# Edge states of a two-stage vision block: where ScalarE makes a chunk's exponentials

## The diff under test

Only the order of ScalarE's program in this stage changes. The function that made a chunk's exponentials, waited for its scans and stored its states is cut in two. The exponentials of chunk n now stand before the experts that run beside it (those of block n + 1), and the store of its states stays behind them. The instructions and their semaphores are the same.

```diff
-            def states_of(i, s):
+            def exps_of(i, s):
                 act.wait_ge(dx_ready, 2 * i + s + 1)
                 nc.scalar.activation(ex[:], dx[:], ACT.Exp)
                 nc.scalar.activation(weight[:], dx[:, 1], ACT.Exp).then_inc(ex_ready, 1)
+
+            def states_of(i, s):
                 act.wait_ge(st_ready, 2 * i + s + 1)
                 act.dma_start(res_c[2 * i + s], st[:, s]).then_inc(stored[s], 16)
 
             experts_of(0, 0)
             with act.Fori(0, TURNS - 1) as i:
+                exps_of(i, 0)
                 experts_of(i, 1)
                 states_of(i, 0)
+                exps_of(i, 1)
                 experts_of(i + 1, 0)
                 states_of(i, 1)
+            exps_of(TURNS - 1, 0)
             experts_of(TURNS - 1, 1)
-            for s in range(2):
-                states_of(TURNS - 1, s)
+            states_of(TURNS - 1, 0)
+            exps_of(TURNS - 1, 1)
+            states_of(TURNS - 1, 1)
```

## The program it belongs to

```python
# per edge, sorted by destination (524,288 edges, 4 heads, 4 experts)
e     = leaky_relu(a_src[src] + a_dst[dst], 0.2)
e_max = segment_max(e, dst)
ee    = exp(e - e_max[dst])
denom = segment_sum(ee, dst)
agg   = segment_sum(h[src] * ee, dst) / denom
# per token (32,768 tokens), for each of 4 experts
hh    = gelu(x @ W1[ei] + b1[ei], approximate=False)
y_ei  = hh @ W2[ei] + b2[ei]
```

## Where the time went without the edit

| | us |
|---|---|
| median of 3 runs | 10286.14 |
| lowest and highest run | 10280.94 and 10291.95 |
| the profiled execution's own time | 10283.93 |
| span of the profile | 10281.6 |
| TensorE busy | 8044.6 (78%) |
| VectorE busy | 5917.8 (58%) |
| GpSimd busy | 5067.1 (49%) |
| ScalarE busy | 2193.2 (21%) |

### Its profile

One profiled execution on the slowest core, in us unless ns is written; L12 is line 12 of the kernel. 1 busy time (PEld: TensorE's weight loads), 2 busy tenths in 40 slices (PEclk: granted clock), 3 DMA queues, 4 the chain that ended last, 5 costly groups with the idle time before them and its releaser, 6 DMA issues. The chain is left out here.

```text
span 10281.6 us, 110292 instructions
## 1 busy us (share of the span) xinstructions
PE 8044.6 (78%) x35999; PEld 4411.9 (43%) x36319; DVE 5917.8 (58%) x11198; ACT 2193.2 (21%) x4106; POOL 5067.1 (49%) x4689
## 2 busy tenths in 40 slices
PE   6888888879954888848788888878887888888445
PEld 5656665556742444423333333333333333333211
DVE  5666666556669878744444444444444444444478
ACT  3444444323311222211111111111111111111000
POOL 2333333300013355357666666666666666666453
PEclk9898888889977999979899989999998999999777
DMA  2000000022110223241111111111111111111455
GB/s 91 35 28 33 25 24 25 23 80 65 57 66 25 51 53 57 39 78 32 42 34 34 39 37 34 34 42 34 34 35 41 34 34 39 37 34 34 76 174 186
DMA packets 402808, 506.71 MB, mean 49 GB/s; under 512 B 240341, under 2 KB 317966, under 8 KB 380050
## 3 DMA queue, kind: packets, MB, share of 16 engines
q1 hardware_dynamic: 224658, 260.43, 9.3%
q0 software_dynamic: 145536, 69.81, 5.9%
q10 hardware_dynamic: 32256, 171.98, 4.1%
HBM read 241.79 MB, written 263.86 MB: 49 GB/s over the span
## 5 line engine op out<-in xcount | busy, mean ns | idle before, releaser
L1743 POOL DMA_INDIRECT e_row<-rows_dram,e_idx x3520 | 3350.0, 952 | 1654.5 <-issue 1062.6
L1645 PE MATMUL e_found<-e_pieces,e_hot 128*128 128x512 bf16 x13504 | 3124.2, 389 | 27.5 <-issue 14.0
L1645 PEld LDWEIGHTS e_found<-e_pieces,e_hot 128*128 128x128 bf16 x13824 | 1391.8, 101 | 1599.6 <-issue 166.0
L1801 DVE TENSOR_TENSOR e_prod<-e_found,e_pick 128x512 f32<-128x512 f32 x576 | 397.5, 690 | 1320.4 <-PE e_found L1645 1315.0
L1704 ACT ACTIVATE e_hid<-e_bank,e_b 128x512 f32<-128x512 f32 x512 | 351.6, 687 | 3442.7 <-PE e_bank L1658 3436.9
L1631 PE MATMUL e_spread<-keep_ident,e_code 128*128 128x128 f32 x1156 | 248.7, 299 | 959.9 <-DVE e_hot L1775 844.6
L1841 DVE TENSOR_TENSOR e_msg<-e_row,e_ex 128x1024 f32<-128x1024 f32 x64 | 78.2, 1222 | 1182.1 <-ACT e_weight L1715 1182.1
L387 POOL COPY a_xc<-a_xp 128x1573 f32<-128x1573 f32 x104 | 411.5, 3960 | 672.9 <-PE a_bank L441 560.7
L1775 DVE TENSOR_TENSOR e_hot<-e_spread,e_lows 128x1024 bf16<-128x1024 f32 x578 | 701.6, 1214 | 40.7 <-PE e_spread L1631 40.7
L1631 PEld LDWEIGHTS e_spread<-keep_ident,e_code 128*128 128x128 f32 x1156 | 227.4, 204 | 1086.5 <-DVE e_hot L1775 896.8
L1053 POOL DMA_INDIRECT c_yt<-yb_dram,keep_slots x256 | 384.5, 1502 | 580.3 <-DVE c_yg L1273 501.0
(11 more groups left out here) (375 smaller groups left out, 11874.2 us busy)
## 6 DMA issues: line engine op xcount, KB each, us to landing
ys_dram<-e_y ACTq DMA_DIRECT2D x64, 1024.0 KB, 3.9
f_ye<-ys_dram SPq DMA_DIRECT2D x64, 1024.0 KB, 4.8
e_row<-rows_dram,e_idx POOLq DMA_INDIRECT x3520
res_dram<-e_st ACTq DMA_DIRECT2D x64, 768.0 KB, 3.3
xb_dram<-a_taps SPq DMA_DIRECT2D x4, 5120.0 KB, 31.1
b_tok<-xb_dram SPq DMA_DIRECT2D x80, 256.0 KB, 2.6
yb_dram<-b_y ACTq DMA_DIRECT2D x80, 256.0 KB, 2.0
x_dram<-a_xs SPq DMA_DIRECT2D x9, 2048.0 KB, 6.3
```

The source lines that it names most:

```text
L1645: mm = nc.tensor.matmul(found[k % 2][:].rearrange("p s c -> p (s c)"), hot[:, k % 2, g], pieces[:, q, g].rearrange("p s c -> p (s c)"), st ...
L1743: nc.gpsimd.indirect_dma_start(row[:, s, u], None, rows, bass.IndirectOffsetOnAxis(ap=idx[:, s, u:u + 1], axis=0)).then_inc(gath[s], 16)
L1801: nc.vector.tensor_tensor(prod[:, k % 2], found[k % 2][:], pick[:, j].unsqueeze(2).broadcast_to([P, HS, HF]), ALU.mult).then_inc(masked, 1)
```

## Expected

GpSimd's gathers, 68.9 us a chunk, were to bind: the last message product would start near 9016 instead of 9658.6, taking 642 us from 10286, to 9644, put at 9650 for occasional slow gathers. Range 9615 to 9740 us.

## Timing with the edit

The edit saved 6.2% of the run time.

The kernel with the change takes 9651.94 us (median of 8 runs, 9648.64 to 9661.55); the kernel before, run beside it, 10289.14 us (8 runs). The ratio is 0.9383, with a 95% interval from 0.9373 to 0.9394: 637 us less. The profiled execution took 9653.45 us, its span is 9651.1 us.

A forecast was written before the change was run, and what follows sets the result against it.

The forecast's parts named there:

- The main cause: VectorE's message product waited 18.93 us for ScalarE's late exponentials, leaving TensorE idle 13.70 us; a chunk took 78.2 us.
- The limit of the gain: GpSimd's gather queue: 55 gathers a chunk at 1.254 us, 68.9 us, a floor that a faster TensorE loop cannot lower.
- The end of the stage: Gathers unbroken from 4595.4 to near 9008, last message product about 8 us later, near 9016, instead of 9658.6.
- the sum itself: Whole kernel: the last message product's earlier start takes 642 us from 10286, giving 9644 us.
- the 6 us added for slow gathers: GpSimd: a little allowed for occasional slow gathers, lifting the forecast from 9644 to 9650 us.
- One term: TensorE, ScalarE, VectorE loop after the change: 49.5 us up to `dx`, 3.6 loads and exponentials, 14.1 experts; 67.2 us.
- the two loops: The TensorE, ScalarE, VectorE loop at 67.2 us a chunk and GpSimd's gathers at 68.9, said to lie within 2 us.
- the upward room of the range: Slowing of experts or look-ups by more than 2 us a chunk would add 63 times the excess; range top 9740.
- The way to slower: TensorE without its long pause gets the lower clock in part of the stage: about 10,500 us; chance of slower 0.02.
- three look-ups of 10.2 us: TensorE at the lower clock: three look-ups a chunk double from 5.1 to 10.2 us, making the chunk about 82 us.

## Afterwards

### Why the prediction was right

**The main cause.** Before the change ScalarE made a chunk's exponentials only after the GELU work of the next chunk, and VectorE waited for them, 1182 us in 64 chunks. TensorE needed a one-hot that stood behind that wait in VectorE's program and idled 13.7 us a chunk. It then restarted slowly: from 7017.7 to 7022 us the granted clock was 0.50 of full speed, and 23 matmuls of a look-up took 6.86 us instead of 5.13 (timeline of the kernel before):

```profile
7018.76 6.86 PE L1645 MATMUL e_found<-e_pieces,e_hot 128*128 128x512 bf16 x23 [0.22 <-issue]
...
7031.29 5.13 PE L1645 MATMUL e_found<-e_pieces,e_hot 128*128 128x512 bf16 x23
```

The change takes the wait away: the chunk falls from 78.2 to 68.4 us on the mean, and the kernel from 10289.14 to 9651.94 us. With ScalarE's old order kept and VectorE's wait alone taken away, at the price of the wrong chunk's exponentials, the kernel took 9799.92 us. Its distance to the changed one, 148.0 us, is 149.5 us of longer gathers, and these come with the place of the exponentials, which lay in the on-chip buffer there instead of an accumulation bank: the changed kernel with that place alone altered took 9853.55 us, its gathers 200.6 us longer. With the change for every second chunk only, TensorE paused once per late chunk, 31 times, and the kernel took 9776.81 us.

**The limit of the gain was right.** The prediction held that GpSimd's gathers, 55 a chunk at 1.254 us, would bind at 68.9 us a chunk once TensorE's pause was gone, and that they would run without a break. They do, and once GpSimd's first lead is used up a chunk takes 68.8 us. With 48 of the 55 gathers the changed kernel fell to 9287.95 us and 62.5 us a chunk, while the same cut left the kernel before at 10288.76 us. The gathers bind only after the change.

**The end of the stage was right within 15 us.** It was put at 9016 us for the last message product, and came at 9030.3. About half of that is that the gathers started 7.5 us later (4602.9 against 4595.4). The rest is their issue gaps, 1072.6 us in sum against the 1062.6 that the prediction read from the trace of before, where 61 of the gaps were counted as waits for VectorE. The predicted time was missed by 2 us only, and that close a hit is luck: the sum itself gave 9644 us, the stage ended 14 us later than summed, and the 6 us added for slow gathers, a shorter rest of the kernel (621 against 623 us) and the scatter of the runs (9648.64 to 9661.55) made up for it. What the sum can claim is the 14 us by which it missed the end of the stage.

**One term was mis-sized, without effect on the time.** The loop of TensorE, ScalarE and VectorE was summed to 67.2 us (49.5 us of look-ups up to `dx`, 3.6 us of table loads and exponentials, 14.1 us of experts). It measured 62.5 us, in the first chunks after the change and with 48 of the 55 gathers. The sum put loads and exponentials behind `dx` in a row with TensorE's work. But where gathers do not delay it, `dx` is ready while TensorE is still on look-up 1 of the next chunk (7033.65 us against the experts' first matmul at 7035.20, with 48 gathers), and the exponentials and the load for GELU are over (7035.97) when GELU's first input is there (7036.26); the load of the exponentials' table is made ahead, in ScalarE's idle time. And the slow restart inside the 49.5 us is gone. What is left is TensorE's own work alone: nine look-ups at 5.4 us and experts of 13.9 us. The statement that the two loops lie within 2 us of each other was therefore wrong (they lie over 6 us apart), and the upward room of the range was not needed.

**The way to slower did not come.** The fear was that a busier TensorE would be granted the lower clock, 1.2 instead of 2.4 GHz, in part of the stage. The opposite is seen: from 7000 to 8000 us the mean granted clock rose from 0.91 to 0.97 of full speed as the busy time rose from 820 to 928 us, and with 48 of the 55 gathers, where TensorE hardly pauses, it was 1.00 at 996 us. The lower clock stands behind pauses in both kernels. The change took away the pause of 13.7 us; the new one before the experts is 6.3 us at most. After one of 6.17 us four matmuls still took 3.78 us instead of 1.88 at a granted clock of 0.50, after one of 3.47 us 1.98. The price that the prediction put on this way was also summed loosely: three look-ups of 10.2 us on top of its 67.2 us give 82.5 us a chunk and about 10,560 us, not 10,500.

### What to carry to other kernels

An engine with slack can still set the pace through the order of its program. Where a busier engine waits for a small result of it, look at what the idle one does between the moment its input is ready and the moment it starts, and move the small work ahead.

When a wait is taken out, price each other engine's own work per turn first: the gain ends at the largest of them. Here this floor gave the end of a stage of 4,435 us within 15 us, while the sum around the loop was off by 7%. And a half-applied change can bring far more than half of the gain, if the floor cuts only the second half.

### What the runs showed of the hardware

Where VectorE's operands lie changes GpSimd's speed. With the exponentials in an accumulation bank, the gathers averaged 951 ns. With nothing changed but their place, the on-chip buffer, so that the message product and the 20 short scans of a chunk read both operands from there, the average rose to 1008 ns. The scans themselves stayed at medians of 350 to 354 ns. In 62 of 64 chunks one gather then took 3.35 to 3.57 us, until the row of scans was over; the kernel lost 202 us of its 637. ScalarE's writes of the exponentials moved too, but the long gathers lie beside VectorE's work: in the chunk around 7071 us the gather that ran beside the exponentials took 1.01 us.

A switch of ScalarE's table costs the load and little else in this trace: the last exponential ends at 7032.93 us, the load of 1.28 us starts at 7032.94 and the first GELU at 7034.24. The Trainium skill, page "ScalarE: Activation LUTs", section "What ACT_TABLE_LOAD costs", gives the same 1283 ns for the load but 2.66 us for the whole switch; here the whole gap is 1.31 us, and the measurement decides.
